# Pooling groups of 4, 3, 3, 4 and 2 quads, and the experts' bias products in a late attention slot

**Profile.** One profiled execution on the slowest core, in us unless ns is written; L12 is line 12 of the kernel. 1 busy time (PEld: TensorE's weight loads), 2 busy tenths in 40 slices (PEclk: granted clock), 3 DMA queues, 4 the chain that ended last, 5 costly groups with the idle time before them and its releaser, 6 DMA issues.

```text
span 1904.0 us, 35529 instructions
## 1 busy us (share of the span) xinstructions
PE 1769.8 (93%) x10789; PEld 1273.9 (67%) x10789; DVE 1526.9 (80%) x3377; ACT 1346.5 (71%) x3865; POOL 918.6 (48%) x1544
## 2 busy tenths in 40 slices
PE   3999999999999987999997899999999999989998
PEld 2778888888887765887775666666666666654443
DVE  5788888888888865566756998999999989886665
ACT  1567776776767753443444999999999999986765
POOL 1122232232232210032237999999999999983200
PEclk9999999999999998999996999999999999999999
DMA  3311111111111100000000000000000000004554
GB/s 95 100 40 44 34 38 46 34 36 47 36 34 46 30 1 1 1 1 1 1 1 1 2 2 2 2 2 2 2 2 2 2 2 2 2 13 173 195 214 164
DMA packets 30520, 69.05 MB, mean 36 GB/s; under 512 B 14108, under 2 KB 14748, under 8 KB 28028
## 3 DMA queue, kind: packets, MB, share of 16 engines
q1 hardware_dynamic: 30332, 66.78, 10.8%
HBM read 45.12 MB, written 2.36 MB: 25 GB/s over the span
## 4 chain that ended last, share of the span: by engine, by line
PE 24%; POOL 18%; issue 10%; DVE 7%; ACT 2%; DVEq 0%; POOLq 0%; ACTq 0%
POOL apb L1575 5%; PE ps L65 4%; PE ps L67 3%; PE ps L66 3%; PE ps L1778 3%; POOL atq L1561 3%; POOL aqr L1561 2%; POOL atq L1568 2%; POOL aqr L1568 2%; PE ps L1201 1%; PE ps L1218 1%; PE ps L1764 1%; PE ps L1228 1%; PE ps L1189 1%; DVE apT L1336 1%
## 5 line engine op out<-in xcount | busy, mean ns | idle before, releaser
L1461 ACT ACTIVATE apb<-ps,amx 128x128 f32<-128x128 f32 x1024 | 362.3, 377 | 11.0 <-DVE amx L1321 8.7
L1575 POOL TENSOR_TENSOR apb<-apb,arc 128x512 f32<-128x512 f32 x256 | 265.8, 1043 | 54.9 <-DVE arc L1329 54.6
L1461 ACT ACTIVATION_READ_ACCUMULATOR apb<-ps,amx 128x1 f32 x1024 | 223.5, 218 | 0.0
L1201 PEld LDWEIGHTS ps<-const,apb 128*128 128x128 f32 x1024 | 109.5, 141 | 153.1 <-DVE apT L1336 85.5
L583 POOL TENSOR_TENSOR h0h<-h0h,const 128x1 fp32r<-128x1 f32 x256 | 46.6, 217 | 338.6 <-DVE h0l L479 338.6
L65 PE MATMUL ps<-h0h,w123h 128*128 128x512 f32 x512 | 203.4, 397 | 0.0
L66 PE MATMUL ps<-h0l,w123h 128*128 128x512 f32 x512 | 203.1, 397 | 0.0
L67 PE MATMUL ps<-h0h,w123l 128*128 128x512 f32 x512 | 203.0, 396 | 0.0
L1336 DVE COPY apT<-ps 128x512 f32<-128x512 f32 x256 | 171.5, 670 | 35.4 <-PE ps L1201 34.9
L1201 PE MATMUL ps<-const,apb 128*128 128x128 f32 x1024 | 166.0, 285 | 34.7 <-DVE apT L1336 28.6
L479 DVE SCALAR_TENSOR_TENSOR h0l<-ps,h0h 128x1024 fp32r<-128x1024 f32 x128 | 156.1, 1219 | 46.9 <-ACT h0h L383 46.9
(11 more groups left out here) (325 smaller groups left out, 5035.6 us busy)
## 6 DMA issues: line engine op xcount, KB each, us to landing
h<-gates SPq DMA_DIRECT2D x8, 2048.0 KB, 7.2
atq<-gates SPq DMA_DIRECT2D x8, 2048.0 KB, 7.1
x0k<-x0h SPq DMA_DIRECT2D x128, 72.0 KB
x<-in_x SPq DMA_DIRECT2D x32, 192.0 KB, 2.6
x0k<-x0l SPq DMA_DIRECT2D x64, 72.0 KB
x0k<-x0h SPq DMA_DIRECT2D x64, 48.0 KB
out<-akT SPq DMA_DIRECT2D x16, 128.0 KB, 1.9
x0k<-x0l SPq DMA_DIRECT2D x32, 48.0 KB
```

The costliest lines, as they stand in the source:

```text
L1201: last = pe.transpose(ps[:, TB, h * T:(h + 1) * T], pb[:, i % 2, 4 * k + h, :], K["ident"])
L1461: last = ac.activation(pb[:, i % 2, head, :], ps[:, SB[n % 3], h * T:(h + 1) * T], ACT.Exp, bias=mx[:, k, h:h + 1], accum_out=sm[:, i % 2, ...
L1575: po.tensor_tensor(p, p, rc[:, i % 2, 4 * k:4 * k + 4].unsqueeze(2).to_broadcast([T, 4, T]), ALU.mult).then_inc(S["pn"], 1)
```

**Starting point.**

- measured time, median of 3: 1906.0 us
- span of the profiled execution: 1904.0 us
- TensorE matmuls busy: 1769.8 us (93%)
- VectorE busy: 1526.9 us (80%)
- ScalarE busy: 1346.5 us (71%)
- GpSimd busy: 918.6 us (48%)

**Reference program.**

```python
h = tok(x)         # four strided convs, each with a norm; then per item f [T, C]:
#   z = gelu(gelu(f @ w1 + b1) @ w2 + b2);  imp = sigmoid(z @ w3 + b3) + TEMP
#   imp = imp / sum(imp, 1) * (T / 2);  cs = cumsum(imp, 1)
#   p = max(cs[:, :, None] - arange(Tn), 0);  wmat = differences of p along n and t
#   pooled = einsum('btn,btc->bnc', wmat, f);  h = relu(norm over channels(pooled.T))
h = h + attn(layernorm(h))     # 16 query heads, 1 key head, rope, rms norm, causal softmax
h = h + ffn(layernorm(h))      # 8 experts, the 2 best of each token; xn = (...) * gamma + beta
#   logits = xn @ Wr + br;  y_e = gelu(xn @ W1[e] + b1[e]) @ W2[e] + b2[e]
```

**Change tried.** The third and the fourth boundary of the groups differ: sizes 4, 3, 3, 4, 2 in place of 4, 3, 3, 3, 3. A group is full in slot 4b+1, b being the quad after its last one, so the fourth is full in slot 57 instead of 53 and the fifth stays at 65. The inverse root of the fourth group moves from slot 66 to 70, that of the last from 78 to 77, that of the third from 54 to 58. The nine bias products move from slot 68 to attention slot 100 (slot 182) and from the bank of the query transposes to the bank of the keys; their two additions on VectorE move from slot 70 to 183; TensorE's wait for these in slot 72 goes, and the bank's list of readers takes its place.

```diff
-    GROUPS = ((0, 4), (4, 7), (7, 10), (10, 13), (13, 16))
+    GROUPS = ((0, 4), (4, 7), (7, 10), (10, 14), (14, 16))
     full = {g: 4 * b + 1 for g, (a, b) in enumerate(GROUPS)}
-    normed = {g: full[g + 1] + 1 if g < LAST else full[g] + 13 for g in full}
+    normed = {g: full[g] + 13 if g == LAST - 1 else full[g + 1] + 1 if g < LAST else full[g] + 12 for g in full}
...
-    U, YB, LB, TB, BB, XB, PB = (3, 4, 2), 0, 1, 6, 4, 7, 5
+    U, YB, LB, TB, XB, PB = (3, 4, 2), 0, 1, 6, 7, 5
...
-    at_bias = FIRST + 8
+    at_bias = 100
-    at_weight = {FIRST + 7: 0, FIRST + 10: 5}
+    at_weight = {FIRST + 7: 0, 101: 5}
...
         def bias_terms():
+            bank_free(XB)
             pe.wait_ge(S["set"], 1)
             for e in range(E):
-                pe.matmul(ps[:, BB, e:1 + e], fw1[0:DH, e, :], fcol[0:DH, 1:2], start=True, stop=True,
+                pe.matmul(ps[:, XB, e:1 + e], fw1[0:DH, e, :], fcol[0:DH, 1:2], start=True, stop=True,
                           skip_group_check=True)
-            pe.matmul(ps[:, BB, E:2 * E], betab, fwr[0:DH, :], start=True, stop=True, skip_group_check=True
+            pe.matmul(ps[:, XB, E:2 * E], betab, fwr[0:DH, :], start=True, stop=True, skip_group_check=True
                       ).then_inc(S["sp"], 1)
+            readers[XB].append((S["set"], 3))
...
-            if u == at_bias + 4:
-                pe.wait_ge(S["set"], 3)
...
-                ve.tensor_tensor(b1p, ps[:, BB, 0:E], fb1[:], ALU.add)
-                ve.tensor_tensor(brp, ps[:, BB, E:2 * E], fbr[:], ALU.add).then_inc(S["set"], 1)
+                ve.tensor_tensor(b1p, ps[:, XB, 0:E], fb1[:], ALU.add)
+                ve.tensor_tensor(brp, ps[:, XB, E:2 * E], fbr[:], ALU.add).then_inc(S["set"], 1)
```

**Effect.** New time over old: 1.0024, so close to no change.

The changed kernel takes 1910.83 us (median of 8 runs, 1908.47 to 1915.3), the kernel before in the same set 1906.6 us (8 runs). The ratio is 1.0024, with an interval of 1.0013 to 1.0035: 4.6 us slower, between 2.5 and 6.7. The profiled execution is a long one of its kind, with a span of 1913.3 us.

The account below looks back on a forecast made before the run. A chain through all engines between MLP and attention was taken to set the pace; -3.9 - 4.3 - 2.6 + 5 + 6.5 + 1 gave about +1.7 us, hence 1907.5 us, no measurable change, range 1899 to 1916.

Parts of the forecast that it names:

- terms for the regrouping: Between MLP and attention: `x_t(0)` 5 us later, transposes back costing 6.5 us, less 4.3 and 2.6 us from the smaller last group.
- delay of attention's first transpose: Between MLP and attention: the fourth group's later weights hold GpSimd until 1003.7, so `x_t(0)` slips from 999.81 to about 1005.
- transposes back among the query projections: At the first query projections: the fourth group's four transposes back and relus move among them, costing 4 to 9 us.
- What the last group gives back: Before attention's first scores: one quad less saves GpSimd 4.3 us; no transpose back behind the scores saves TensorE 2.6 us.
- gain of taking the products out of the chain: Between MLP and attention: bias products and their wait, on TensorE from 1005.22 to 1009.16, leave the chain, saving about 3.9 us.
- price of the products in attention: At attention slot 100: the products cost TensorE up to 3.5 us, of which about 1 us shows.

**Why the prediction was right in its range, and its sum too low.**

The forecast was 1907.5 us, no measurable change, from a sum of +1.7 us; 1910.83 us was measured, 4.6 us above the kernel before (2.5 to 6.7). It is within the forecast range and within 0.3%, but it is a slowdown clear of noise, and the forecast sum was too low.

**The main cause is the regrouping.** With the new group sizes alone, and the bias products left where they were, the kernel is 7.6 us slower (ratio 1.0040, 1.0026 to 1.0054). With the products' move alone it is unchanged (0.9998, 0.9989 to 1.0007). A group of four quads that fills in slot 57 brings 17 us of GpSimd work, and the pooling, whitening and transposing that follow, out of the shadow of the MLP into the stretch in which a chain through all engines sets the pace.

Where the time goes is read from the traces, one execution of each kernel. The common zero below is the third MLP layer of quad 12 (956.25 us in the kernel before, 958.41 us in the changed one), the last one ahead of everything that the change moves; the end of the stretch is taken at the ninth softmax normalisation of attention. With the new groups alone that normalisation comes 5.5 us later. The forecast's terms for the regrouping, 5 + 6.5 - 6.9 us, add up to 4.6 us.

**The delay of attention's first transpose was right.** The forecast let GpSimd start the fourth group's pooling weights at 986.5 us and end at 1003.7, and attention's first transpose, `x_t(0)`, slip from 999.8 to about 1005, 5 us. In the trace the weights run from 987.24 to 1004.54, and `x_t(0)` starts at 1005.84 behind 2.80 us of waiting for GpSimd; from the common zero it is 3.9 us later than before. With the layernorm's four operations moved ahead of the weights, `x_t(0)` comes 2.4 us earlier, the first scores 3.3 us and the ninth normalisation 3.1 us; the time falls by 1.5 us by its ratio, which is not clear of noise. So over half of the slip is GpSimd's order; in what remains, the fourth group's own transposes and pooling matmuls stand ahead of `x_t(0)` on TensorE without a gap.

**The transposes back among the query projections were right in kind and about right in size.** The forecast took 6.5 us for them. With the new groups alone the way from `x_t(0)` to the first scores is 7.1 us longer than before. Of that, 3.6 us lie between the first and the third query projection (14.3 us in place of 10.7); how much of the rest belongs to these transposes is not shown. With the groups of before and the products late, moving three such transposes among the projections made the first and the third 14.9 us apart instead of 10.2, and the kernel took 1908.5 us instead of 1905.1 (2.3 us by the ratios, whose intervals just overlap). The mechanism is VectorE's order: a whitening waits behind the rope of the projection before it, a transpose back waits 2.5 us for that whitening, and the next projection stands behind the transpose.

**What the last group gives back came out near the forecast, and in part by luck.** The forecast counted 4.3 us for one quad less on GpSimd and 2.6 us for the transpose back that no longer stands behind the first scores, 6.9 us. The changed kernel's trace shows 5.4 us (5.5 with the new groups alone), all of it behind the first scores. GpSimd wins nothing ahead of them: the last group's weights start later (1012.86 against 1005.69 us) and end at about the same distance from the common zero (63.1 against 63.3 us). Behind the scores the forecast had only the transpose's 2.6 us. There the granted clock is also higher, 1.00 in place of 0.84, and TensorE is busy 4.0 us less for about the same instructions; the forecast did not have this, and how the 5.4 us divide between the two is not shown.

**The gain of taking the products out of the chain was right.** 3.9 us were forecast. With that move alone the ninth normalisation comes 4.2 us earlier, and with the new groups it comes 4.8 us earlier for it.

**The term that was mis-sized is the price of the products in attention.** The forecast put 1 us on it, of up to 3.5 us of TensorE. The five traces with the products in attention slot 100 have a step of 3.3 to 5.1 us there, in the changed kernel 4.9 us; the trace with the new groups and the products early has none. In the changed kernel TensorE works on the products for 2.3 us and 0.6 us, and towards their end its granted clock falls to 1.2 GHz (in the five traces for 3.4 or 6.8 us), so that attention's next matmuls take almost twice their time. By the traces the parts of the change are +5.5 us for the regrouping, -4.8 for the products' leaving and +4.9 for their price, 5.6 us together (4.6 us by the times), where the forecast had +4.6, -3.9 and +1. The first two misses cancel; the price is what the sum lacked.

The step itself is shown; that it is worth as much in the median time is not. Without any product the kernel took 1911.1 us, as long as the changed one, but there two copies of 0.65 and 1.31 us on VectorE stand in for the additions and make a step of 1.3 us themselves, and each of the two ratios is uncertain by 2 us. With the eight products of W1 done twice the kernel took 1914.3 us, 3 us more by ratios whose intervals overlap, and the step grew by only 0.2 us.

So a move that frees 3.9 us at one place pays little in the end. Between the two kernels with the groups of before it is 0.4 us, not clear of noise; between the two with the new groups it is 3 us by the ratios (7.6 against 4.6 us), and these intervals overlap too.

The Trainium skill has a clock gate for TensorE that follows how busy the engine has recently been (page "TensorE: Matmul & The Clock Gate", Part 1, "What's actually happening"), with 1.2 GHz as its idle and 2.4 GHz as its busy state. The two levels are those of the traces here. No row here shows TensorE idle for long ahead of the fall in attention slot 100: in the five traces its longest wait in the 8 us before it is 0.44 us, so idleness in the profile's sense does not announce it.

**What to carry to other kernels.**

Work that hides under a long stage costs nothing only as long as it ends there: before moving a boundary later, add up what then runs after the stage's end, on every engine, and look at what stands behind it in the order of each engine's queue. A zero for comparing two traces has to lie ahead of everything that the change moves. Where two chains share engines in a fixed order, a late step of the one (a whitening) behind an early step of the other (a rope) costs more than its own duration. And work moved from a slack stretch into a dense one is priced at the dense stretch's own pace, the clock that it leaves behind included.

**What the runs showed of the hardware that was not expected.**

A short run of small matmuls (sixteen with one column, two with eight) in the middle of dense work brought TensorE's clock down. In all five kernels that have these products in attention slot 100 the granted clock falls there. It stays low for 3.4 us in three of them (the products' move alone; the same with the fourth group's transposes back later; the changed kernel with the eight products of W1 done twice) and for 6.8 us in two (the changed kernel; the same with the layernorm earlier). In the three without the products there (the kernel before, the new groups alone, the changed kernel with the products left out) it stays at 1.00. The length of the fall does not follow the length of the run: twice the products had the shorter fall. One execution of each kernel was profiled, and what in these matmuls brings the clock down is open.

Two copies of 128 x 8 values took 0.65 and 1.31 us on VectorE, where two additions from PSUM of the same size took 0.16 us each in the changed kernel. Each copy ended within 0.03 us of the end of a GpSimd instruction that ran beside it (1310.72 and 1310.69 us, 1311.94 and 1311.92 us); that they waited for GpSimd is likely and was not tested.
